# A two-layer transformer forward pass: another way through the last block's output projection, norm and store

## The chip, the cores and the metric

The kernel runs on one core of one Trainium2 chip. The metric is the device time of one execution in microseconds (us), as a median of several runs. The same program is also executed once under the hardware profiler, and that one execution is what the rows below show. The engines are named as in the profile: PE is TensorE's matrix multiplication, PEld its weight load, DVE is VectorE, ACT is ScalarE, POOL is GpSimd, SP is SyncE, which here issues the DMA transfers.

## The reference, cut to what matters

The input is 4 sequences of 2048 rows of 256 values. Two layers follow each other; the change touches the end of the second.

```
x  = x + attention(norm(x)) + gated_ffn(norm(x))            # layer 0
xn = norm(x)                                                # layer 1
q, k, v  = xn @ Wq + bq, xn @ Wk + bk, xn @ Wv + bv         # 8 heads of 64
attn     = softmax(q.k * scale over the 64 channels' heads)
state_t  = decay * state_(t-1) + (1 - decay) * attn * v_t   # a scan over the 2048 rows
out      = (q * state + sigmoid(q * aug)) @ Wo + bo         # 512 -> 256
out      = (out - mean) * rsqrt(var + 1e-6) * ln_scale + ln_bias
x        = x + out + tanh(xn @ W @ A1 @ A2 + bias)
```

## The kernel before, in words

The program has three stages: projections and gated feed-forward of layer 0, the softmax attention of layer 0 (by far the longest), and all of layer 1. The last stage works on blocks of 512 rows, four to a sequence, sixteen in all. `run_dense` runs a function `step` for each block: blocks 0 and 1 ahead of a loop, twelve blocks in a loop of three turns, and blocks 14 and 15 behind it, written out. Every engine has its own `step`, in program order; engines meet at semaphores only, and PSUM banks are handed round by counters (`Banks`). Nothing orders the work but the code of each engine.

Layer 1 is pipelined over the blocks: in the step of block c the projections and the scan of block c are computed, the output projection of block c-1 (`output2`), and the norm of block c-2. So two blocks are still unfinished when the last step ends, and what is written behind the last `run_dense` call of each engine closes them. The last block is called block 15 here, the one before it block 14. In `step` of the last block DVE scans four groups of channels in two halves (`scan_heads` with 0 and with 2; the results are tile o2, written in line 1373), with block 14's `take_output` between them. Behind the step this is left, in the kernel before:

- ACT (`output_hi`, line 882) rounds the whole of o2, 128 x 2048 values, to the short format that PE multiplies fast, into o2_hi; POOL (`output_lo`, line 1554) subtracts, which gives the rest, o2_lo. PE then multiplies o2_hi and o2_lo with the split weights: 48 matmuls of 128 x 256 (line 655), two row tiles to a PSUM bank.
- DVE (`take_output`, line 1335) halves the product and adds the bias bo into tile z2, two operations of 128 x 512, then takes mean and variance of each of the four row tiles (lines 1301 and 1304), and `roots` (lines 1314 to 1318) makes of them a scale and a shift by fifteen small operations with a drain between most of them.
- ACT (`output_normal`, line 1001) applies scale and shift to z2. POOL (`finish`, lines 1565, 1567, 1569) multiplies by ln_scale, adds ln_bias and adds the residual rows in tile xc. SP (line 585) stores xc.

There is one tile z2 for all blocks, so `take_output` waits for the counter y_ready, which POOL raises at the end of `finish` of the block before:

```
dve.wait_ge(y_ready, turn * NC + (c + OPEN))
```

In the closing code `finish` of block 14 and of block 15 stand behind each other on POOL, and block 15's behind its `output_lo`.

Of the kernel before, what the change touches and what calls it, by code (L numbers as in the profile page):

```python
# [39 lines left out]
def build(nc, a, out):  # L40
# [12 lines left out]
    with top:  # L53
        def sem(name):
            return top.enter_context(nc.semaphore(name))
# [4 lines left out]
        def allocator(stack):  # L60
# [174 lines left out]
            sem("at_full"), sem("at_hi_ready"), sem("o2_hi_ready"), sem("xn2_hi_ready"))  # L235
        o2_full = sem("o2_full")
        z2_ready, fb_ready, f2_ready, y_ready = (
            sem("z2_ready"), sem("fb_ready"), sem("f2_ready"), sem("y_ready"))
# [92 lines left out]
        def there(segment, c):  # L331

            return segment != "tail" or c < NC

        def end_phase(eng, n):
# [79 lines left out]
        def _(sp):  # L415
# [199 lines left out]
            store(TURNS, NC - 2)  # L615
            store(TURNS, NC - 1)
            for c in range(NC):
                sp.wait_ge(out_stored[c], 16 * B)


        @block.tensor
        def _(pe):
# [219 lines left out]
            def step(segment, turn, c):  # L842
# [29 lines left out]
                if c >= 1:  # L872
                    output2(banks, turn, c - 1)

            run_dense(pe, SEG3, step)
            output2(Banks(pe, ring3, "tail", TURNS), TURNS, NC - 1)


        @block.scalar
        def _(act):  # L880
# [168 lines left out]
            def output_normal(turn, c):  # L1049
                act.wait_ge(roots_ready, turn * NC + (c + 4))  # L1050
                normalise2(z2, z2, 1).then_inc(z2_ready, 1)
# [47 lines left out]
            run_dense(act, SEG3, step)  # L1099
            output_hi(TURNS, NC - 1)  # L1100
            output_normal(TURNS, NC - 2)
            output_normal(TURNS, NC - 1)


        @block.vector
        def _(dve):
# [277 lines left out]
            def step(segment, turn, c):  # L1384
# [41 lines left out]
                if c >= 1:  # L1426
                    dve.wait_ge(o2_ready, turn * NC + c)
                scan_heads(banks, turn, c, 0)
                if c >= 1:
                    take_output(banks, turn, c - 1)  # L1430
                scan_heads(banks, turn, c, 2)
                dve.drain().then_inc(o2_full, 1)
                if segment == "head" and c == 0:
                    dve.wait_ge(sums_in[2], 16)
                    v.reciprocal(last_sums[:, :], last_sums[:, :]).then_inc(recip_ready[2], 1)

            run_dense(dve, SEG3, step)
            roots([1])
            take_output(Banks(dve, ring3, "tail", TURNS), TURNS, NC - 1)
            roots([1])  # L1440


        @block.gpsimd
        def _(pool):
# [137 lines left out]
            run_dense(pool, SEG3, step)  # L1582
            output_lo(TURNS, NC - 1)
            finish(TURNS, NC - 2)
            finish(TURNS, NC - 1)

# [43 lines left out]
```

## Time and profile before

| what | us |
|---|---|
| median of 3 runs | 3516.2 |
| the runs | 3509.39 to 3516.36 |
| the profiled execution | 3513.2 |
| its span from first to last instruction | 3511.4 |
| PE busy in the span | 3378.7 (96%) |
| DVE busy | 3121.2 (89%) |
| ACT busy | 2773.2 (79%) |
| POOL busy | 1612.0 (46%) |

The busy shares are those of the whole span and come mostly from the attention stage. The change touches what happens after about 3465 us; there the chain of waits and the timelines of the engines are to be read, not the shares. In a timeline a row is a start, a length, and what ran; in square brackets stands the engine's idle time before it and what ended it. All starts count from the start of the span.

### The profile page before, as it was taken

What the parts mean: (1) busy time and instruction counts of PE and PEld (TensorE: products, weight loads), DVE (VectorE), ACT (ScalarE), POOL (GpSimd) and SP (SyncE); (2) the same over time, 40 slices, a digit from 0 to 9 for tenths busy, and PEclk for the clock granted to TensorE, in tenths of its full rate; (3) what the DMA queues carried; (4) which work ended last, traced back from release to release, by engine and by line L of the source; (5) the groups of instructions that cost most, each with busy time, mean ns of one, the idle gap of its engine ahead of it and who ended that gap; (6) DMA issues with size and microseconds to landing.
All of it is one profiled execution on the core that took longest, in us unless ns stands there. A gap on an engine that the chain in (4) does not pass through costs nothing.

```text
span 3511.4 us, 87949 instructions
## 1 busy us (share of the span) xinstructions
PE 3378.7 (96%) x29392; PEld 1815.0 (52%) x29392; DVE 3121.2 (89%) x6136; ACT 2773.2 (79%) x5222; POOL 1612.0 (46%) x2619
## 2 busy tenths in 40 slices
PE   7999799999999999999999999999999998999995
PEld 5777444444444444444444444444444446878885
DVE  7887699999899999999998999999999965878785
ACT  4555199999899998999998999989999995555553
POOL 6888344444344444344443444444444431555544
PEclk9999699999999999999999999999999999999998
DMA  4554411111112111111121111112111121112110
GB/s 152 148 152 137 108 23 25 24 24 25 24 24 37 30 23 25 24 25 24 32 35 25 24 24 25 24 25 37 30 24 24 25 63 38 51 50 72 55 55 24
DMA packets 92187, 159.53 MB, mean 45 GB/s; under 512 B 18624, under 2 KB 54944, under 8 KB 85344
## 3 DMA queue, kind: packets, MB, share of 16 engines
q1 hardware_dynamic: 91744, 153.86, 19.8%
q8 instruction: 248, 4.06, 0.5%
q14 instruction: 195, 1.60, 0.2%
HBM read 93.01 MB, written 60.82 MB: 44 GB/s over the span
## 4 chain that ended last, share of the span: by engine, by line
PE 73%; issue 7%; POOL 5%; DVE 5%; POOLq 3%; ACT 2%; DVEq 2%; DMA 1%; SPq 0%; ACTq 0%
PE psum L749 31%; PE psum L727 21%; PE psum L736 19%; POOLq L1459 3%; POOL r_cos L1460 2%; PE psum L655 1%; POOL r_sin L1458 1%; POOL x_in L1468 1%; POOL parts L1464 1%; DVE psum L1360 1%; DVE stats L1301 1%; ACT xn L1001 1%; ACT z L1001 1%; DVEq L1299 1%; ACT aw_wide L1087 0%
## 5 line engine op out<-in xcount | busy, mean ns | idle before, releaser
L1223 DVE TENSOR_REDUCE max_part<-psum 128x1 f32<-128x512 f32 x3846 | 2350.5, 678 | 91.6 <-PE psum L727 74.6
L972 ACT ACTIVATE probs<-psum 128x512 f32<-128x512 f32 x4096 | 2159.4, 604 | 216.6 <-PE psum L736 208.5
L727 PE MATMUL psum<-k_stk,q_stk 48*128 48x512 f32 x4096 | 1474.5, 455 | 31.2 <-DMA k_stk<-scratch_k 17.6
L736 PE MATMUL psum<-q_stk,k_stk 50*128 50x512 f32 x4096 | 1459.7, 451 | 2.3 <-ACT probs L972 2.3
L749 PE MATMUL psum<-probs,v_head 128*32 128x340 f32 (+3 forms) x16384 | 1210.2, 390 | 0.1
L1495 POOL TENSOR_TENSOR mx_half<-mx_copy 128x256 f32<-128x256 f32 x750 | 378.7, 505 | 1186.2 <-ACT mx_copy L882 1111.6
L727 PEld LDWEIGHTS psum<-k_stk,q_stk 48*128 48x128 f32 x4096 | 658.7, 188 | 498.1 <-issue 444.2
L736 PEld LDWEIGHTS psum<-q_stk,k_stk 50*128 50x128 f32 x4096 | 655.9, 186 | 455.9 <-ACT probs L972 435.5
L749 PEld LDWEIGHTS psum<-probs,v_head 128*32 128x32 f32 x16384 | 378.0, 109 | 489.1 <-issue 465.3
L1499 POOL TENSOR_TENSOR mx_copy<-mx_half,mx_copy 128x256 f32<-128x256 f32 x500 | 297.7, 595 | 73.5 <-issue 0.2
L1497 POOL TENSOR_SCALAR mx_half<-mx_half 128x256 f32<-128x256 f32 x750 | 233.2, 311 | 120.7 <-issue 120.7
L882 ACT ACTIVATE parts<-r_cos 128x512 fp32r<-128x512 f32 x64 | 38.5, 623 | 161.2 <-POOL r_cos L1460 161.2
L882 ACT ACTIVATE mx_copy<-psum 128x512 f32<-128x512 f32 x250 | 155.2, 621 | 0.0
L1065 ACT ACTIVATE q<-psum,col 128x512 f32<-128x512 f32 x64 | 44.1, 690 | 136.6 <-PE psum L655 136.6
L1537 POOL TENSOR_TENSOR a_raw<-a_raw,a_sum 128x1024 f32<-128x1024 f32 x16 | 38.4, 2398 | 185.7 <-DMA a_sum<-scratch_r 185.7
L1554 POOL TENSOR_TENSOR o_lo<-o,o_hi 128x2048 fp32r<-128x2048 f32 x16 | 73.7, 4604 | 64.1 <-ACT o_hi L882 64.1
L1464 POOL TENSOR_TENSOR parts<-r_cos,parts 128x512 fp32r<-128x512 f32 x64 | 81.1, 1279 | 40.6 <-ACT parts L882 40.6
L1499 POOL TENSOR_TENSOR mx_fold<-mx_half,mx_copy 128x64 f32<-128x64 f32 x250 | 79.9, 320 | 37.5 <-issue 1.5
L655 PE MATMUL psum<-w_hi_o,o_hi 128*128 128x256 f32 x256 | 74.9, 293 | 15.6 <-POOL o_lo L1554 15.6
L1458 POOL TENSOR_TENSOR r_sin<-r_sin,sin_t 128x512 f32<-128x512 f32 x64 | 82.3, 1285 | 13.3 <-DVE r_sin L1188 13.3
L1460 POOL TENSOR_TENSOR r_cos<-r_cos,r_sin 128x512 f32<-128x512 f32 x64 | 82.0, 1281 | 9.1
L655 PE MATMUL psum<-xn_hi,w_qk_hi 128*128 128x512 f32 x128 | 55.2, 431 | 25.0 <-DVE x_in L1210 18.8
(173 smaller groups left out, 3765.8 us busy)
## 6 DMA issues: line engine op xcount, KB each, us to landing
q_stk<-scratch_q SPq DMA_DIRECT2D x192, 128.0 KB, 4.3
k_stk<-scratch_k SPq DMA_DIRECT2D x192, 128.0 KB, 7.4
scratch_q<-parts SPq DMA_DIRECT2D x32, 512.0 KB, 3.6
scratch_k<-parts SPq DMA_DIRECT2D x32, 512.0 KB, 4.4
scratch_o<-o_head SPq DMA_DIRECT2D x256, 34.0 KB
x_in<-in_x SPq DMA_DIRECT2D x16, 512.0 KB, 3.8
scratch_x<-x_in SPq DMA_DIRECT2D x16, 512.0 KB, 4.5
a_raw<-scratch_o SPq DMA_DIRECT2D x32, 256.0 KB
```

Source lines behind the costliest of these rows:

```text
L655: last = mm(dst, stationary(i, k).bitcast(F32R), moving(m, k).bitcast(F32R), start=(n == 0), stop=(n == len(pairs) - 1))
L727: mm(psum[:, NST + n % NMX, :], q_stk[buffer(u)][rows, q0:q0 + P].bitcast(F32R), k_stk[buffer(u)][rows, k0:k0 + 512].bitcast(F32R), start= ...
L736: mm(psum[:, n % NST, :], k_stk[buffer(j)][rows, kt * P:(kt + 1) * P].bitcast(F32R), q_stk[buffer(j)][rows, q0:q0 + 512].bitcast(F32R), st ...
L749: last = mm(psum[32 * c:32 * c + 32, 7, q0:q1], v_head[buffer(j)][:, score_head(c), kt, :], probs[kt % NP][:, c * 512 + q0:c * 512 + q1], ...
L882: return nc.scalar.activation(dst, src, ACT.Copy)
L972: nc.scalar.activation(probs[kt % NP][:, c * 512:(c + 1) * 512], psum[:, n % NST, :], ACT.Exp, scale=HD ** -0.5).then_inc(st_free[n % NST], 1)
L1223: v.tensor_reduce(max_part[g_off % 3][:, row, chunk:chunk + 1], psum[:, NST + n % NMX, :], AX.X, ALU.max)\
L1458: g_.tensor_tensor(r_sin[j][:, :], r_sin[j][:, :], sin_t[:, c * CH:(c + 1) * CH], ALU.mult)
L1460: g_.tensor_tensor(r_cos[j][:, :], r_cos[j][:, :], r_sin[j][:, :], ALU.add).then_inc(rot_ready, 1)
L1495: g_.tensor_tensor(mx_half[:, 0:width], src[:, 0:width], src[:, width:2 * width], ALU.subtract)
L1497: g_.tensor_scalar(mx_half[:, 0:width], mx_half[:, 0:width], FLOAT_MAX, 0.0, ALU.min, ALU.max)
L1499: last = g_.tensor_tensor(dst, mx_half[:, 0:width], src[:, width:2 * width], ALU.add)
```

## The change

Only the last block is treated in a new way; all before its scan stays. (Line numbers of the changed program are some 30 to 60 higher.)

- A drain of DVE between the two halves of the last scan tells ACT that the first half of o2 is there. ACT rounds each half by itself, 128 x 1024. The rest of the first half is made by POOL, that of the second half by DVE.
- PE runs the 48 matmuls in two groups of 24: first the two channel groups of the first half for all four row tiles, then those of the second half into the same two banks, which are handed over after the second group.
- The product goes into xn2, a tile that is free by then, so DVE no longer waits for y_ready. Its norm stays on DVE: (z - mean) * ln_scale as one operation per row tile ahead of `roots`, and z * scale + x as one per row tile behind it. ln_bias is added to x by POOL beforehand. ACT and POOL have no part in the last block's norm any more.
- SP stores the last block in two halves, each after its own two row tiles, and both behind block 14's store.

```
--- before.py
+++ after.py
@@ -234,6 +234,8 @@
         at_full, at_hi_ready, o2_hi_ready, xn2_hi_ready = (
             sem("at_full"), sem("at_hi_ready"), sem("o2_hi_ready"), sem("xn2_hi_ready"))
         o2_full = sem("o2_full")
+        half_full, half_hi, half_lo = sem("half_full"), sem("half_hi"), sems("half_lo", 2)
+        bias_in_x, last_rows = sem("bias_in_x"), sem("last_rows")
         z2_ready, fb_ready, f2_ready, y_ready = (
             sem("z2_ready"), sem("fb_ready"), sem("f2_ready"), sem("y_ready"))
 
@@ -331,6 +333,10 @@
         def there(segment, c):
 
             return segment != "tail" or c < NC
+
+        def is_last_block(segment, c):
+
+            return segment == "tail" and c == NC - 1
 
         def end_phase(eng, n):
 
@@ -613,9 +619,14 @@
 
             run_dense(sp, SEG3, step)
             store(TURNS, NC - 2)
-            store(TURNS, NC - 1)
-            for c in range(NC):
+            for half in range(2):
+                sp.wait_ge(last_rows, half + 1)
+                dst = out_rows[B * S - CH + 2 * half * P:B * S - CH + 2 * (half + 1) * P, :]
+                sp.dma_start(dst.rearrange("(t p) d -> p t d", p=P), xc[NC - 1][:, 2 * half:2 * half + 2, :])\
+                    .then_inc(out_stored[NC - 1], 16)
+            for c in range(NC - 1):
                 sp.wait_ge(out_stored[c], 16 * B)
+            sp.wait_ge(out_stored[NC - 1], 16 * (B + 1))
 
 
         @block.tensor
@@ -872,8 +883,26 @@
                 if c >= 1:
                     output2(banks, turn, c - 1)
 
+            def last_output(half):
+
+                banks = Banks(pe, ring3, "tail", TURNS)
+                pe.wait_ge(half_lo[half], 1)
+                o, w = (o2_hi, o2_lo), (w_hi["o2"], w_lo["o2"])
+                for pair in range(2):
+                    item = ("wo", NC - 1, pair)
+                    dst = banks.claim(item)
+                    for i in range(2):
+                        t0 = (2 * pair + i) * P
+                        for k in (2 * half, 2 * half + 1):
+                            for n, m in ((0, 0), (0, 1), (1, 0)):
+                                last = mm(dst[:, i * D:(i + 1) * D], o[n][:, k, t0:t0 + P].bitcast(F32R), w[m][:, k, :].bitcast(F32R),
+                                          start=(k == 0 and i == 0 and n + m == 0), stop=(k == IT - 1 and n == 1), skip_group_check=True)
+                    if half == 1:
+                        last.then_inc(banks.full(item), 1)
+
             run_dense(pe, SEG3, step)
-            output2(Banks(pe, ring3, "tail", TURNS), TURNS, NC - 1)
+            for half in range(2):
+                last_output(half)
 
 
         @block.scalar
@@ -1097,9 +1126,11 @@
                     banks.arrived(("wo", c - 1, 1))
 
             run_dense(act, SEG3, step)
-            output_hi(TURNS, NC - 1)
+            for half in range(2):
+                js = slice(2 * half, 2 * half + 2)
+                act.wait_ge(half_full, half + 1)
+                copy(o2_hi[:, js, :].bitcast(F32R), o2[:, js, :]).then_inc(half_hi, 1)
             output_normal(TURNS, NC - 2)
-            output_normal(TURNS, NC - 1)
 
 
         @block.vector
@@ -1426,18 +1457,43 @@
                 if c >= 1:
                     dve.wait_ge(o2_ready, turn * NC + c)
                 scan_heads(banks, turn, c, 0)
+                if is_last_block(segment, c):
+                    dve.drain().then_inc(half_full, 1)
                 if c >= 1:
                     take_output(banks, turn, c - 1)
                 scan_heads(banks, turn, c, 2)
-                dve.drain().then_inc(o2_full, 1)
+                dve.drain().then_inc(half_full if is_last_block(segment, c) else o2_full, 1)
                 if segment == "head" and c == 0:
                     dve.wait_ge(sums_in[2], 16)
                     v.reciprocal(last_sums[:, :], last_sums[:, :]).then_inc(recip_ready[2], 1)
 
+            def last_rows_out():
+
+                banks, z, xp = Banks(dve, ring3, "tail", TURNS), xn2, xc[NC - 1]
+                for pair in range(2):
+                    item = ("wo", NC - 1, pair)
+                    src = banks.arrived(item).rearrange("p (t d) -> p t d", t=2)
+                    v.scalar_tensor_tensor(z[:, 2 * pair:2 * pair + 2, :], src, 0.5,
+                                           row_bc[:, 0:1, :].to_broadcast([P, 2, D]),
+                                           ALU.mult, ALU.add).then_inc(banks.free(item), 1)
+                moments(z, 1)
+                dve.drain()
+                for t in range(TT):
+                    v.scalar_tensor_tensor(z[:, t, :], z[:, t, :], mv2[:, 1, t, 0:1], row_bc[:, 2, :], ALU.subtract, ALU.mult)
+                dve.wait_ge(z2_ready, TURNS * NC + NC - 1)
+                roots([1])
+                dve.wait_ge(bias_in_x, 1)
+                dve.drain()
+                for half in range(2):
+                    for t in (2 * half, 2 * half + 1):
+                        v.scalar_tensor_tensor(xp[:, t, :], z[:, t, :], nt2[:, 0, 1, t:t + 1], xp[:, t, :], ALU.mult, ALU.add)
+                    dve.drain().then_inc(last_rows, 1)
+
             run_dense(dve, SEG3, step)
+            dve.wait_ge(half_hi, 2)
+            v.tensor_tensor(o2_lo[:, 2:4, :].bitcast(F32R), o2[:, 2:4, :], o2_hi[:, 2:4, :], ALU.subtract).then_inc(half_lo[1], 1)
             roots([1])
-            take_output(Banks(dve, ring3, "tail", TURNS), TURNS, NC - 1)
-            roots([1])
+            last_rows_out()
 
 
         @block.gpsimd
@@ -1580,9 +1636,12 @@
                 add_feed_forward(turn, c)
 
             run_dense(pool, SEG3, step)
-            output_lo(TURNS, NC - 1)
+            pool.wait_ge(half_hi, 1)
+            g_.tensor_tensor(o2_lo[:, 0:2, :].bitcast(F32R), o2[:, 0:2, :], o2_hi[:, 0:2, :], ALU.subtract).then_inc(half_lo[0], 1)
+            pool.drain()
+            xp = xc[NC - 1]
+            g_.tensor_tensor(xp[:, :, :], xp[:, :, :], row_bc[:, 3:4, :].to_broadcast([P, TT, D]), ALU.add).then_inc(bias_in_x, 1)
             finish(TURNS, NC - 2)
-            finish(TURNS, NC - 1)
 
 
 # ---- launch: one core; the host only lays data out ----
```

On POOL the closing code before is this (xc2 belongs to block 14, xc3 to block 15, z2 is the shared tile of the norm):

```order
L1559 TENSOR_TENSOR xc3<-xc3,f21 128x1024 [waits f2_ready]
L1554 TENSOR_TENSOR o2_lo<-o2,o2_hi 128x2048 [waits o2_hi_ready]
L1565 TENSOR_TENSOR z2<-z2,row_bc 128x1024 [waits z2_ready]
L1567 TENSOR_TENSOR z2<-z2,row_bc 128x1024
L1569 TENSOR_TENSOR xc2<-xc2,z2 128x1024
L1565 TENSOR_TENSOR z2<-z2,row_bc 128x1024 [waits z2_ready]
L1567 TENSOR_TENSOR z2<-z2,row_bc 128x1024
L1569 TENSOR_TENSOR xc3<-xc3,z2 128x1024
```

The three operations on block 15 are gone from the end of this list, the subtraction is half as long, and the addition of the bias to xc3 stands ahead of block 14's three operations. The same place now:

```order
L1615 TENSOR_TENSOR xc3<-xc3,f21 128x1024 [waits f2_ready]
L1640 TENSOR_TENSOR o2_lo<-o2,o2_hi 128x1024 [waits half_hi]
L1643 TENSOR_TENSOR xc3<-xc3,row_bc 128x1024
L1621 TENSOR_TENSOR z2<-z2,row_bc 128x1024 [waits z2_ready]
L1623 TENSOR_TENSOR z2<-z2,row_bc 128x1024
L1625 TENSOR_TENSOR xc2<-xc2,z2 128x1024
```

On DVE, from the end of the last scan (o2, the second half) on, before; the rows left out are the small ones of `roots` (mv2 holds mean and variance, nt2 scale and shift):

```order
L1373 SCALAR_TENSOR_TENSOR o2<-psum,gate2 128x512 [waits qs_ready,bank_full5]
L1314 TENSOR_SCALAR psum<-mv2 128x4
...
L1335 SCALAR_TENSOR_TENSOR z2<-psum,row_bc 128x512 [waits bank_full4,y_ready]
L1335 SCALAR_TENSOR_TENSOR z2<-psum,row_bc 128x512 [waits bank_full2]
L1301 BN_STATS stats21<-z2 128x6 x4
L1304 BN_AGGR mv2<-stats21 128x2 x4
```

Now block 14's roots stand behind a new subtraction that waits for ACT, and block 15's own roots stand between two groups of four operations whose two tensor operands both lie in SBUF:

```order
L1404 SCALAR_TENSOR_TENSOR o2<-psum,gate2 128x512 [waits qs_ready,bank_full5]
L1494 TENSOR_TENSOR o2_lo<-o2,o2_hi 128x1024 [waits half_hi]
L1345 TENSOR_SCALAR psum<-mv2 128x4
...
L1476 SCALAR_TENSOR_TENSOR xn2<-psum,row_bc 128x512 [waits bank_full4]
L1476 SCALAR_TENSOR_TENSOR xn2<-psum,row_bc 128x512 [waits bank_full2]
L1332 BN_STATS stats21<-xn2 128x6 x4
L1335 BN_AGGR mv2<-stats21 128x2 x4
L1482 SCALAR_TENSOR_TENSOR xn2<-xn2,mv2,row_bc 128x256 x4
L1345 TENSOR_SCALAR psum<-mv2 128x4 [waits z2_ready]
...
L1489 SCALAR_TENSOR_TENSOR xc3<-xn2,nt2,xc3 128x256 [waits bias_in_x]
```

The one wait for y_ready is gone there; a wait for block 14's z2_ready has come ahead of block 15's roots, and the last four operations wait for POOL's bias.

## Rows read from the trace of the kernel before

**Rows 1.** Chain that ended last, from 3470 us: start, length, what.

```profile
3477.27 1.92 ACT o_hi L882
3479.26 4.50 POOL o_lo L1554
...
3491.14 9.47 issue
...
3503.11 2.36 POOLq L1568
3505.58 2.36 POOLq L53
```

**Rows 2.** Timeline of DVE, from 3466 us: start, length, engine, line, operation, tiles, shape.

```profile
3466.36 1.28 DVE L1373 SCALAR_TENSOR_TENSOR o<-psum,gate 128x512 f32<-128x512 f32 x2
...
3475.86 1.28 DVE L1373 SCALAR_TENSOR_TENSOR o<-psum,gate 128x512 f32<-128x512 f32 x2
3477.32 0.17 DVE L1314 TENSOR_SCALAR psum<-mv 128x4 f32<-128x4 f32 x1 [0.19 <-issue]
...
3480.35 0.16 DVE L1318 TENSOR_TENSOR nt<-psum,nt 128x4 f32<-128x4 f32 x1
3491.17 0.69 DVE L1335 SCALAR_TENSOR_TENSOR z<-psum,row_bc 128x512 f32<-128x512 f32 x1 [10.66 <-POOL xc L1569]
3492.22 0.69 DVE L1335 SCALAR_TENSOR_TENSOR z<-psum,row_bc 128x512 f32<-128x512 f32 x1 [0.36 <-PE psum L655]
3493.00 1.41 DVE L1301 BATCH_NORM_STATS2 stats<-z 128x6 f32<-128x256 f32 x4
3494.47 0.38 DVE L1304 BATCH_NORM_AGGREGATE mv<-stats 128x2 f32<-128x6 f32 x4
...
3496.12 0.17 DVE L1118 TENSOR_TENSOR psum<-psum,nt 128x4 f32<-128x4 f32 x1 [0.41 <-issue]
```

**Rows 3.** Timeline of PE: end of block 14's matmuls, then block 15's.

```profile
3467.94 0.28 PE L655 MATMUL psum<-w_hi_o,o_lo 128*128 128x256 f32 x1
3483.81 0.58 PE L655 MATMUL psum<-w_hi_o,o_hi 128*128 128x256 f32 x1 [15.59 <-POOL o_lo L1554]
...
3489.11 0.32 PE L655 MATMUL psum<-w_hi_o,o_hi 128*128 128x256 f32 x1
...
3491.90 0.28 PE L655 MATMUL psum<-w_hi_o,o_lo 128*128 128x256 f32 x1
```

**Rows 4.** Windows of 1 us: busy PE, PEld, DVE, ACT, POOL, then granted clock, DMA.

```profile
3473.00:3474.00 1.00, 0.00 (x0) 0.00 (x0) 1.00 (x2) 0.00 (x0) 0.00 (x0) 0.50 0.00 0
...
3489.00:3490.00 1.00, 1.00 (x10) 1.00 (x10) 0.00 (x0) 0.00 (x0) 1.00 (x1) 0.91 0.00 0
```

**Rows 5.** Timelines of ACT and POOL in the closing code.

```profile
3498.50 2.07 ACT L1001 ACTIVATE z<-z,nt 128x256 f32<-128x256 f32 x4 [15.88 <-DVE nt L1318]
...
3465.13 2.40 POOL L1559 TENSOR_TENSOR xc<-xc,f 128x1024 f32<-128x1024 f32 x1
```

**Rows 6.** Groups by line and shape: count, busy us, mean ns of one, idle before.

```profile
L882 ACT ACTIVATE a_hi<-a_raw 128x1024 fp32r<-128x1024 f32 x16 | 16.8, 1052 | 13.2 <-POOL a_raw L1537 13.2
L1542 POOL TENSOR_TENSOR a_lo<-a_raw,a_hi 128x1024 fp32r<-128x1024 f32 x16 | 38.2, 2389 | 10.3 <-ACT a_hi L882 10.3
```

**Rows 7.** Timeline of DVE and of POOL in the first stage, same stretch.

```profile
58.73 1.66 DVE L1138 SCALAR_TENSOR_TENSOR xn<-x_in,mv,psum 128x256 f32<-128x256 f32 x4
...
57.98 1.27 POOL L1460 TENSOR_TENSOR r_cos<-r_cos,r_sin 128x512 f32<-128x512 f32 x1
```

**Rows 8.** One source line of DVE (ns min/median/max), and two rows of a timeline.

```profile
L1251 DVE TENSOR_TENSOR neg_hl<-neg_max,neg_hl x64: 160/260/455, 424.9 to 2858.3; 128x16 fp32r<-128x16 f32 x64
...
808.78 0.73 POOL L1495 TENSOR_TENSOR mx_half<-mx_copy 128x256 f32<-128x256 f32 x1 [3.67 <-ACT mx_copy L882]
809.09 0.45 DVE L1251 TENSOR_TENSOR neg_hl<-neg_max,neg_hl 128x16 fp32r<-128x16 f32 x1
```

**Rows 9.** Windows of 0.5 us in the last store; last column GB/s.

```profile
3509.00:3509.50 0.50, 0.00 (x0) 0.00 (x0) 0.00 (x0) 0.00 (x0) 0.00 (x0) 0.50 1.05 354
```

## The prediction, made before the changed kernel ran

> **What bounds the kernel now.** The change touches only what follows the last scan, so I read the end of the chain of waits first [rows 1], then the timelines of the engines that it names [rows 2, 3, 5]. The scan's second half ends on DVE at 3475.86 + 1.28 = 3477.14 us [rows 2]. From there to the end of the span at 3511.4, 34.3 us, one engine works at a time: ACT rounds (1.92), POOL subtracts (4.50, to 3483.76) [rows 1], PE multiplies from 3483.81 to 3492.18 [rows 3], DVE writes the second part of z from 3492.22 and has the moments by 3494.47 + 0.38 = 3494.85 [rows 2], its roots run to 3498.5, ACT scales until 3498.50 + 2.07 = 3500.57 [rows 5], POOL does three operations until 3505.58 + 2.36 = 3507.94 [rows 1], and the store takes the last 3.45. The longest wait in the timeline is a trap: DVE stood 10.66 us before its first z, and the row names POOL's end of block 14 at 3491.14 [rows 2]. But the second z waited for PE until 3492.22. A buffer of its own alone would move the first z and gain nothing; it is needed because PE is to end earlier.
>
> **The change part by part.** The sum goes against the profiled execution: 3513.2 us, of which the span is 3511.4; the 1.8 us around it stay. It lies 3.0 below the median of the runs shown, inside their spread of 7.0.
>
> *First half, beside other work.* o2's first half is done at 3466.36 + 1.28 = 3467.64 [rows 2]. ACT's rounding also waits for PE's last matmul of block 14, at 3468.22 [rows 3]. It takes 1.05 for 128 x 1024, POOL's subtraction 2.39 [rows 6]; POOL is free since 3467.53 [rows 5]. So PE starts its first 24 matmuls at 3471.9. At the lower clock 24 took 5.30 us before (3483.81 to 3489.11 [rows 3]), so they end by 3477.2, under DVE's second scan half; PE can start the second group at 3479.8 at the earliest, so 2.6 us of cover are left. Cost zero. POOL's new addition of the bias, 2.40 (as its operation of the same size in [rows 5]), ends near 3474.3 and is wanted after 3495. The added drain on DVE delays the rest of the scan by some 0.15, the spacing that a drain costs between the small operations of roots.
>
> *Second half, on the path.* Scan end 3477.3; ACT 3477.4 to 3478.5; DVE's subtraction. Two DVE operations of 128 x 512 take 1.28 [rows 2], so one of 128 x 1024 is put at 1.2: to 3479.8. Its bounds are half of that pair, 0.64, and POOL's 2.39. Then 24 matmuls. The granted clock was 0.50, its level of 1.2 GHz, in 3473 to 3474, after PE had stood since 3468.22, and came back to 2.4 GHz only in the window from 3489, when PE had run for over 5 us [rows 4]. PE will stand again before the second group, so I take the lower level: 5.3 plus the length of the last, end at 3485.3 instead of 3492.18, **-6.9**. At the higher level 24 take 2.9 (24 x 0.12, from 3489.11 to 3491.90 for 23 steps [rows 3]), end at 3482.9.
>
> *Block 14, pushed back.* Its roots, 3477.32 to 3480.51 before [rows 2], now queue behind the subtraction: 3479.95 to 3483.15. ACT's 2.07 then lets POOL's three operations begin at 3485.3 instead of 3483.7, spaced by 2.47 [rows 1]: 3485.3, 3487.8, 3490.3, end 3492.7. Before, nothing of DVE ran beside them but waits; now the last block's norm does.
>
> *The last block's norm.* z and the moments have their old length, so the moments stand at 3488.0. Then four new operations (z - mean) * ln_scale. Four of this shape took 1.66 in the first stage [rows 7], but with one operand in PSUM. Here both tensors lie in SBUF, and one line of the trace shows what that does beside POOL: DVE's subtraction of 128 x 16 takes 0.16 at best, 0.455 at worst; in the case shown POOL's operation ran 808.78 to 809.51, and DVE's, begun at 809.09, ended at 809.55 [rows 8]. It waited for POOL's operation to end. So the four, ready at 3488.0 when POOL's second operation (3487.8 to 3490.2) has just begun, wait 2.2 and run 3490.2 to 3491.9. By this row the sum keeps the 2.2 us.
> The Trainium skill has the same as a rule (SBUF — State Buffer, "SBUF: two separate sides"): of a DVE operation with two SBUF inputs and a GpSimd operation that reads SBUF, whichever starts first has the shared ports for its whole instruction and the other is blocked. By the rule as by the row the end is late by these 2.2 us; were there no such rule, the sum would be -13.7.
>
> I assume that the four follow each other without POOL between them, since each starts before the one ahead has ended (1.66 for four of 0.47). POOL's third operation then runs 3491.9 to 3494.2, still ahead of the last rows. Roots take 3.2 and a drain: 3495.2. The last four, 1.66 and a drain between the pairs: 3495.4 to 3497.2; POOL is done, so they run free. From the moments to the finished rows that is 9.2 where it was 3507.94 - 3494.85 = 13.1: **-3.9**.
>
> *The store.* Before, 3.45 from POOL's end to the end of the span for 512 KB, of which 1.48 are the transfer at 354 GB/s [rows 9]. The last half saves 0.74: **-0.7**. Block 14's store leaves at 3494.3, the first half at 3496.3; each is through before the next. SP holds both halves behind block 14's store, which costs nothing as long as POOL's third operation ends before 3496.3.
>
> Sum: -6.9 - 3.9 - 0.7 = -11.5, so 3513.2 - 11.5 = 3501.7; I predict 3502.
>
> Unknown prices: the subtraction -0.6 to +1.2; operations with two SBUF tensors, without POOL, between the 1.66 for four and POOL's rate of 2.39 per 1024, up to +0.7 for each of the two groups; a stall of DVE's own issue, 0.41 as in roots before [rows 2], one more or one less.
>
> **The rivals.**
> *POOL gets in between DVE's four.* If the wait is decided anew at each operation, POOL's third starts after the first of the four (3490.7), and the other three run only behind it, 3493.1 to 3494.3. Everything after is 2.4 later: gain 9.1, time 3504.1. For it: one operation of DVE waited for one whole operation of POOL [rows 8]; against it: DVE's next one is there before the last has ended. By the skill's words, "whole instruction" (same page and section), this is the literal reading.
> *No meeting.* With PE at the higher clock, or a cheaper subtraction, the four come during POOL's first operation, start at 3487.7 and push POOL's third against the last four: gain 12.6. With no wait at all 13.7. Time 3499.5 to 3500.6. Against it: the clock row, and the waits of line 1251 in nearly all of its 64 executions (median 0.26 against 0.16).
> *DVE's scan pays for POOL's new work.* POOL is now busy for 4.8 us (3469.4 to 3474.3) beside scan operations that had the time to themselves. If each stood for POOL, the scan ends 4.8 later: gain 6.7, time 3506.5, within 0.2% of before. Against it: the scan reads PSUM and one SBUF tensor, and operations of that kind kept their 1.66 for four with POOL at work beside them [rows 7].
> *Slower: stalls of issue in the long loop.* The new code shifts what the engines fetch; a stall costs 0.41 [rows 2]. If the attention stage's 64 units took one more such stall on the path in every second unit, 28 x 0.41 = 11.5 would eat the gain; at one in each, 64 x 0.41 = 26, it ends at 3528. Against it: the instructions added all stand behind that loop on their engines.
> That the change doesn't hide the first half: it could end 2.6 us later than worked out before it cost anything.
>
> **How the numbers follow.** What a measurement of this kernel can tell from no change is about 0.2%, 7 us. Forecast 0.44, POOL in between 0.22, no meeting 0.18: together 0.84 for faster by over 0.2%. The scan that pays, 0.12, is no change; stalls, 0.04, slower. The cases' own bounds, with the unknown prices, are gains of 7 to 14.5, or 3498.7 to 3506.2 on the profiled execution's level; the runs before lay from 3.8 below to 3.2 above it. So 3495 to 3509.
>
> **What would show it.** In the changed profile: PE's first group starts before the last scan ends, its second some 2.5 us after it, at granted clock 0.50; block 14's three POOL operations begin after DVE's new subtraction and its roots. The step that I am least sure of is the wait: one of the four (z - mean) * ln_scale is longer than 0.47 and ends, or starts, with an operation of POOL, and a gap opens between POOL's second and third. If the second group ends well after 3485, the subtraction or the clock was priced wrong; if the last four operations are long too, POOL was later than I think. A span less than 7 us shorter, or a longer attention stage, makes the prediction wrong.

## The result, and the profile after

The changed kernel took 3504.3 us (median of 7 runs, 3499.89 to 3507.76), the kernel before 3516.1 in the same session (median of 7, 3509.39 to 3516.85). The ratio is 0.9969, with a 95% interval of 0.9958 to 0.9980: faster by 7 to 15 us. The time forecast was 3502, the range 3495 to 3509.

The spans of two single profiles can't be set against each other here. The last scan ended at 3477.14 in the profile of before and at 3481.30 in that of after, though all that the change adds on DVE ahead of it is a drain; over the twelve profiles of this study it ended anywhere from 3471.6 to 3488.0. So all that follows counts from the end of the last scan (the end of DVE's second pair of operations that write o2) to the end of the span, called the tail. It was 34.3 us before; after it is 3505.4 - 3481.30 = 24.1, in a second profile 24.1 again. That is 10.2 less; with the 0.19 that the new drain costs ahead of it, 10.0 in all, where the sum had 11.5.

The timeline of DVE after, as in [rows 2] (start, length, engine, line, operation, tiles, shape; in brackets the idle time before it and what ended that):

```profile
3471.82 1.29 DVE L1366 SCALAR_TENSOR_TENSOR z<-psum,row_bc 128x512 f32<-128x512 f32 x2 [0.20 <-issue]
...
3480.02 1.28 DVE L1404 SCALAR_TENSOR_TENSOR o<-psum,gate 128x512 f32<-128x512 f32 x2
3482.47 1.23 DVE L1494 TENSOR_TENSOR o_lo<-o,o_hi 128x1024 fp32r<-128x1024 f32 x1 [1.17 <-ACT o_hi L911]
...
3488.42 0.69 DVE L1476 SCALAR_TENSOR_TENSOR xn<-psum,row_bc 128x512 f32<-128x512 f32 x1 [0.83 <-PE psum L898]
...
3490.68 0.38 DVE L1335 BATCH_NORM_AGGREGATE mv<-stats 128x2 f32<-128x6 f32 x4
3491.15 6.02 DVE L1482 SCALAR_TENSOR_TENSOR xn<-xn,mv,row_bc 128x256 f32<-128x256 f32 x4
...
3497.63 0.17 DVE L1346 TENSOR_SCALAR psum<-mv 128x4 f32<-128x4 f32 x1 [0.22 <-issue]
...
3500.88 1.88 DVE L1489 SCALAR_TENSOR_TENSOR xc<-xn,nt,xc 128x256 f32<-128x256 f32 x4
```

Two rows have the same shape, four operations of 128 x 256 with two tensors in SBUF: line 1489 takes 1.88 for four with a drain between the pairs, line 1482 takes 6.02. No bracket shows a wait; it lies inside the operations. In narrow windows of the same timeline the four stand one by one:

```profile
3491.15 0.65 DVE L1482 SCALAR_TENSOR_TENSOR xn<-xn,mv,row_bc 128x256 f32<-128x256 f32 x1
3491.73 2.56 DVE L1482 SCALAR_TENSOR_TENSOR xn<-xn,mv,row_bc 128x256 f32<-128x256 f32 x1
3494.21 2.56 DVE L1482 SCALAR_TENSOR_TENSOR xn<-xn,mv,row_bc 128x256 f32<-128x256 f32 x1
3496.69 0.47 DVE L1482 SCALAR_TENSOR_TENSOR xn<-xn,mv,row_bc 128x256 f32<-128x256 f32 x1
```

The timeline of POOL over the same stretch, which is `finish` of block 14 and ahead of it the new bias:

```profile
3475.85 2.38 POOL L1643 TENSOR_TENSOR xc<-xc,row_bc 128x1024 f32<-128x1024 f32 x1 [0.16 <-issue]
3489.18 2.34 POOL L1621 TENSOR_TENSOR z<-z,row_bc 128x1024 f32<-128x1024 f32 x1 [10.95 <-ACT z L1030]
3491.67 2.34 POOL L1623 TENSOR_TENSOR z<-z,row_bc 128x1024 f32<-128x1024 f32 x1
3494.15 2.34 POOL L1625 TENSOR_TENSOR xc<-xc,z 128x1024 f32<-128x1024 f32 x1
```

POOL's three end at 3491.52, 3494.01 and 3496.49; DVE's first three end at 3491.80, 3494.29 and 3496.77, each 0.28 later. POOL's follow each other in steps of 2.48 as they did before (2.47 [rows 1]): DVE waits, POOL does not. The fourth of DVE meets no POOL and takes 0.47.

PE after, as in [rows 3], and then windows of 1 us, as in [rows 4] (busy PE, PEld, DVE, ACT, POOL, granted clock, DMA share, GB/s):

```profile
3475.75 0.58 PE L898 MATMUL psum<-w_hi_o,o_hi 128*128 128x256 f32 x1 [3.56 <-POOL o_lo L1640]
...
3483.75 0.39 PE L898 MATMUL psum<-w_hi_o,o_hi 128*128 128x256 f32 x1 [2.53 <-DVE o_lo L1494]
```

```profile
3480.00:3481.00 1.00, 1.00 (x6) 0.94 (x5) 1.00 (x3) 0.00 (x0) 0.00 (x0) 0.50 0.00 0
...
3483.00:3484.00 1.00, 0.25 (x2) 0.25 (x3) 0.91 (x3) 0.00 (x0) 0.00 (x0) 1.00 0.00 0
3484.00:3485.00 1.00, 1.00 (x8) 1.00 (x8) 0.70 (x6) 0.00 (x0) 0.00 (x0) 0.74 0.00 0
3485.00:3486.00 1.00, 1.00 (x7) 1.00 (x6) 0.70 (x5) 0.00 (x0) 0.00 (x0) 0.50 0.00 0
```

The first group ran at 0.50 (1.2 GHz) and hidden, the second started at 1.00 (2.4 GHz) and fell to 0.50 when it had run for less than 1 us. The end of the chain of waits, which answers [rows 1] (start, length, what):

```profile
3481.38 1.06 ACT o_hi L911
3482.47 1.24 DVE o_lo L1494
3483.75 4.65 PE psum L898 x24
...
3491.15 0.65 DVE xn L1482
3491.80 2.48 DVEq L1342
3494.29 2.88 DVE xn L1482 x2
```

ACT's scaling and POOL's three operations of block 15 are gone from it. It puts 2.48 us of the long stretch down to DVE's sequencer (DVEq), where the rows above show POOL.

### The profile page after: what moved, and what is told of

The parts are those of the page before. It is cut to its first block, busy times and chain, and to the rows that moved or that the text cites. A ratio compares the mean times of both kernels' runs of the same rounds, so it can differ in the third digit from the quotient of the medians.

```text
span 3505.4 us, 87958 instructions
## 1 busy us (share of the span) xinstructions
PE 3385.0 (97%) x29392; PEld 1816.6 (52%) x29392; DVE 3130.4 (89%) x6145; ACT 2771.5 (79%) x5219; POOL 1609.4 (46%) x2617
## 4 chain that ended last, share of the span: by engine, by line
PE 73%; issue 7%; DVE 5%; POOL 5%; POOLq 3%; DVEq 2%; ACT 2%; DMA 1%; SPq 0%; ACTq 0%
PE psum L760 32%; PE psum L738 21%; PE psum L747 19%; POOLq L1515 3%; POOL r_cos L1516 2%; PE psum L666 1%; POOL r_sin L1514 1%; POOL x_in L1524 1%; POOL parts L1520 1%; DVE stats L1332 1%; DVE psum L1391 1%; ACT xn L1030 1%; ACT z L1030 1%; DVEq L1330 1%; DVE qk L1422 1%
## 5 line engine op out<-in xcount | busy, mean ns | idle before, releaser
L911 ACT ACTIVATE o_hi<-o 128x2048 fp32r<-128x2048 f32 (+1 forms) x17 | 30.9, 1816 | 57.1 <-DVEq L1465 51.5
```

The source lines that it names most:

```text
L911: return nc.scalar.activation(dst, src, ACT.Copy)
```

## The experiments

Theory: the tail is shorter by what the sum says, except that three of DVE's four operations with two SBUF tensors waited for an operation of POOL to end, 6.02 - 1.67 = 4.35 us in all (1.67 is measured below). Rivals: the four are long for another reason (cold code, bank or register traffic); or they are covered by something else that ends late; and, on the attribution, the halves or the new norm alone bring the gain. Single times scatter as the scan's end does, and the kernel before itself took 3511.05 (median of 9) beside some of these kernels and 3518.67 (one run) beside others, so each verdict rests on a tail. Where two tails stand in a row, each is from a profile of its own; the others rest on one profile. Moments and tail count from the end of the last scan.

| kernel | tail | moments of block 15 | time (runs) |
|---|---|---|---|
| before | 34.3 | +17.7 | 3516.1 (7) |
| own buffer only | 33.6 | +17.0 | 3516.06 (1) |
| halves only | 35.0 | +18.5 | 3508.39 (1) |
| norm only | 27.7 | +17.7 | 3503.60 (1) |
| changed kernel | 24.1, 24.1 | +9.8, +9.8 | 3504.30 (7), 3504.38 (6) |
| one store | 25.3 | +10.6 | 3501.68 (1) |
| POOL later | 24.7 | +10.6 | 3511.47 (1) |
| POOL with less work | 20.0 | +9.7 | 3495.85 (1) |
| z in PSUM | 20.2, 20.1 | +9.5, +9.8 | 3498.55 (5), 3499.30 (6) |
| z in PSUM, PE kept busy | 20.1 | +8.8 | 3499.48 (1) |

### z in PSUM

DVE's operations on the last block write z back into the PSUM banks of the product, so each has one operand there; POOL's work is unchanged.

```diff
...
-                    v.scalar_tensor_tensor(z[:, 2 * pair:2 * pair + 2, :], src, 0.5,
+                    v.scalar_tensor_tensor(src, src, 0.5,
...
-                    v.scalar_tensor_tensor(z[:, t, :], z[:, t, :], mv2[:, 1, t, 0:1], row_bc[:, 2, :], ALU.subtract, ALU.mult)
+                    v.scalar_tensor_tensor(z[t], z[t], mv2[:, 1, t, 0:1], row_bc[:, 2, :], ALU.subtract, ALU.mult)
...
```

> z of the last block stays in its two PSUM banks, so the four operations with ln_scale and the last four each read one tensor from SBUF and one from PSUM. Measured from the end of the last scan to the end of the span, the changed kernel has 24.1 us. Theory (DVE waits at the shared SBUF ports for one POOL operation per instruction of its own): the four take 1.7 us instead of 6.0, and the tail is 24.1 - 4.3 = 19.8 us; timed, about 14.5 us below the kernel before. Rival (the four are long for another cause, such as the drain, the broadcast or ln_scale itself): they stay at 6.0 and the tail at 24.

Timelines of DVE and of POOL of this kernel:

```profile
3490.93 1.67 DVE L1488 SCALAR_TENSOR_TENSOR psum<-psum,mv,row_bc 128x256 f32<-128x256 f32 x4
...
3496.32 1.87 DVE L1495 SCALAR_TENSOR_TENSOR xc<-psum,nt,xc 128x256 f32<-128x256 f32 x4
```

```profile
3489.20 2.34 POOL L1627 TENSOR_TENSOR z<-z,row_bc 128x1024 f32<-128x1024 f32 x1 [10.94 <-ACT z L1030]
3491.68 2.34 POOL L1629 TENSOR_TENSOR z<-z,row_bc 128x1024 f32<-128x1024 f32 x1
```

The same four take 1.67 instead of 6.02 with POOL's operations at the same places beside them. Operation, shape and the neighbour are the same; what differs is that z is read from PSUM and written back there. (Which of the two it is, the rows of PE kept busy below tell.) The tail is 20.2, 3.9 shorter: 4.35 from the four, 0.2 from PE, and 0.66 given back at the end, where block 14's store now leaves just ahead of the halves (3.3 from the last rows to the end, not 2.64). The expectation had 19.8, and 14.5 us below the kernel before in the medians; they are 12.5 apart.

### POOL with less work

Of POOL's three operations on block 14 only the last is left, so block 14's rows come out without ln_scale and ln_bias.

```diff
-            finish(TURNS, NC - 2)
+            pool.wait_ge(z2_ready, TURNS * NC + NC - 1)
+            xq = xc[NC - 2]
+            g_.tensor_tensor(xq[:, :, :], xq[:, :, :], z2[:, :, :], ALU.add).then_inc(y_ready, 1)
```

> The changed kernel with POOL's first two operations on block 14 (times ln_scale, plus ln_bias) left out, so block 14's rows lack scale and bias; POOL has one operation of 2.3 us there instead of three. Theory of the ports: the first of DVE's four may wait for the end of that one, the other three run free, together under 2.2 us, tail near 20.1 us. Rival (two tensors in SBUF are dear by themselves): four times 1.5, 6 us, tail 24.1.

Timelines of POOL and of DVE:

```profile
3481.90 2.35 POOL L1646 TENSOR_TENSOR xc<-xc,z 128x1024 f32<-128x1024 f32 x1 [10.97 <-ACT z L1030]
```

```profile
3483.86 0.67 DVE L1482 SCALAR_TENSOR_TENSOR xn<-xn,mv,row_bc 128x256 f32<-128x256 f32 x1
```

POOL's only operation ends at 3484.25, DVE's first of the four at 3484.53, again 0.28 later; the other three take 0.47 each. Tail 20.0.

### POOL later

`finish` of block 14 begins only after DVE's four.

```diff
...
-                    v.scalar_tensor_tensor(z[:, t, :], z[:, t, :], mv2[:, 1, t, 0:1], row_bc[:, 2, :], ALU.subtract, ALU.mult)
+                    last = v.scalar_tensor_tensor(z[:, t, :], z[:, t, :], mv2[:, 1, t, 0:1], row_bc[:, 2, :], ALU.subtract, ALU.mult)
+                last.then_inc(scaled, 1)
...
+            pool.wait_ge(scaled, 1)
```

> Nothing is left out: POOL begins its three operations on block 14 only when DVE's four are done. Theory of the ports: the four take 1.7 us and end 11.5 us after the scan; POOL's three then run to 18.9, and now the last four meet them: the first waits for POOL's second operation to end at 16.4, the second for the third at 18.9, end near 22.8 us. Rival (POOL's operations are pushed back by DVE's as much as the other way round): the last four end near 17.2, POOL's third near 19.9, tail about 20.5 to 22.

Timelines of DVE (line 1490 is the last four, one of them also shown alone) and of POOL:

```profile
3495.65 1.67 DVE L1482 SCALAR_TENSOR_TENSOR xn<-xn,mv,row_bc 128x256 f32<-128x256 f32 x4
...
3501.07 4.92 DVE L1490 SCALAR_TENSOR_TENSOR xc<-xn,nt,xc 128x256 f32<-128x256 f32 x4
```

```profile
3502.43 2.56 DVE L1490 SCALAR_TENSOR_TENSOR xc<-xn,nt,xc 128x256 f32<-128x256 f32 x1
```

```profile
3499.89 2.34 POOL L1624 TENSOR_TENSOR z<-z,row_bc 128x1024 f32<-128x1024 f32 x1
3502.36 2.34 POOL L1626 TENSOR_TENSOR xc<-xc,z 128x1024 f32<-128x1024 f32 x1
```

The wait moved with POOL: line 1482 is free, with both tensors in SBUF (1.67), and now two of the last four pay, 4.92 for the four instead of 1.88. The tail missed the expectation by 1.9: PE's second group ran at 1.2 GHz for its whole length (5.5 us, not 4.65), and block 14's store left right ahead of the halves, which put the end 3.7 behind the last rows instead of 2.64.

### Halves only

The projection in halves; norm, buffer and store as before.

```diff
...
-            last_rows_out()
+            take_output(Banks(dve, ring3, "tail", TURNS), TURNS, NC - 1)
+            roots([1])
...
+            finish(TURNS, NC - 1)
...
```

> Only the output projection in halves; norm by ACT and POOL in the shared tile, and one store, as in the kernel before. From the end of the last scan: PE ends at 7.1 us instead of 15.0, but block 14's roots come later, its POOL operations end at 15.2, and only then may DVE write z: moments 18.5, roots 22.1, ACT 24.2, POOL 31.6, end 35.0, no gain against 34.3. Rival (the halves bring their own 8 us whatever stands behind them): 26.4.

Timeline of DVE:

```profile
3486.82 1.29 DVE L1362 SCALAR_TENSOR_TENSOR z<-psum,row_bc 128x512 f32<-128x512 f32 x2 [9.53 <-POOL xc L1600]
```

PE was through at 3479.5, and z waited another 7.3 for POOL's end of block 14, which the subtraction on DVE had also pushed back. The halves alone lose 0.7.

### Own buffer only

The kernel before with a second tile for z of the last block, and nothing else.

```diff
...
-            take_output(Banks(dve, ring3, "tail", TURNS), TURNS, NC - 1)
+            banks = Banks(dve, ring3, "tail", TURNS)
+            for pair in range(2):
...
+                v.scalar_tensor_tensor(xn2[:, 2 * pair:2 * pair + 2, :], src, 0.5,
...
+            moments(xn2, 1)
...
-            finish(TURNS, NC - 1)
+            zp, xp = xn2, xc[NC - 1]
...
```

> The kernel before with one thing altered: z of the last block has a buffer of its own, so DVE's first z no longer waits for POOL's end of block 14. Everything else, the norm by ACT and POOL too, as before. Times from the end of the last scan. Theory (the second z waits for PE's last matmul anyway): the first z starts about 4.8 us earlier, when PE has filled its bank, the second z where it was, tail 34.3, no gain. Rival (the longest wait of the timeline, 10.66 us on POOL's end of block 14, is on the path): a gain of several us, up to 10.66, so a tail down to 23.6.

Timeline of DVE:

```profile
3492.18 0.69 DVE L1444 SCALAR_TENSOR_TENSOR xn<-psum,row_bc 128x512 f32<-128x512 f32 x1 [8.08 <-PE psum L655]
3495.06 0.69 DVE L1444 SCALAR_TENSOR_TENSOR xn<-psum,row_bc 128x512 f32<-128x512 f32 x1 [2.18 <-PE psum L655]
```

Both z's now wait for PE. The tail is 0.7 shorter, all of it PE's: 7.6 us for the 48 matmuls where before had 8.4. The rival, a gain of up to 10.66, falls. In my expectation the first z was wrong: it came 2.6 us earlier (+11.5 against +14.0), not 4.8: its bank is full only after 24 matmuls, and these took 4.75 us, the first 17 of them at 1.2 GHz (one every 0.21 us, then every 0.12).

### Norm only

The new norm, buffer, bias and stores, but the projection whole as before.

```diff
...
-            for half in range(2):
-                last_output(half)
+            output2(Banks(pe, ring3, "tail", TURNS), TURNS, NC - 1)
...
```

> Only the second part of the change: the projection of the last block stays whole as before (ACT rounds all of it, POOL subtracts all of it, 48 matmuls in the old order), the new norm on DVE, its own buffer, the bias ahead and the store in two stay. Times from the end of the last scan; the kernel before had 34.3, the changed one 24.1. Theory (the two parts add up, and DVE's two-SBUF operations wait only where POOL runs beside them): PE ends at +15.0 as before, the second z at +15.8, the moments at +17.7. POOL does its subtraction to +6.6, the bias to +9.1 and the finish of block 14 to about +16.6, so it is through before the four (z - mean) * ln_scale, and these run free, 0.48 each and about 1.7 in all, to +19.5; roots to +23.0, the last four to +24.9, the end at +27.6. Rival (all of the gain hangs on the halves, and the norm's parts are hidden without them): about +34.

Timelines of DVE and of POOL:

```profile
3491.81 1.67 DVE L1458 SCALAR_TENSOR_TENSOR xn<-xn,mv,row_bc 128x256 f32<-128x256 f32 x4
```

```profile
3488.26 2.36 POOL L1599 TENSOR_TENSOR xc<-xc,z 128x1024 f32<-128x1024 f32 x1
```

POOL is done at 3490.62, before the four, and they run free. Tail 27.7, as expected. So the norm gives 6.6 alone and 10.9 on top of the halves (35.0 to 24.1); the halves lose 0.7 alone and give 3.6 on top of the norm (27.7 to 24.1). They bring the moments 7.9 earlier (+17.7 to +9.8), and 4.35 of that goes back to POOL.

### One store

The last block's rows leave in one transfer of 512 KB instead of two of 256 KB.

```diff
-            for half in range(2):
-                sp.wait_ge(last_rows, half + 1)
-                dst = out_rows[B * S - CH + 2 * half * P:B * S - CH + 2 * (half + 1) * P, :]
...
+            sp.wait_ge(last_rows, 2)
+            dst = out_rows[B * S - CH:B * S, :]
...
```

> The changed kernel with the last block's rows stored by one transfer of 512 KB behind the last rows instead of two of 256 KB. Times from the end of the last scan. Theory: only the length of the last transfer changes, 512 KB instead of 256 KB at 354 GB/s, so 0.74 us more: the end 3.4 instead of 2.64 behind the last rows. Rival: the fixed part of a store rules, and the first half costs what it saves, so 2.64 as in the changed kernel.

Timelines of DVE and of POOL:

```profile
3485.23 5.55 DVE L1480 SCALAR_TENSOR_TENSOR xn<-xn,mv,row_bc 128x256 f32<-128x256 f32 x4
...
3494.50 1.88 DVE L1487 SCALAR_TENSOR_TENSOR xc<-xn,nt,xc 128x256 f32<-128x256 f32 x4
```

```profile
3484.89 2.34 POOL L1621 TENSOR_TENSOR z<-z,row_bc 128x1024 f32<-128x1024 f32 x1
3487.38 2.34 POOL L1623 TENSOR_TENSOR xc<-xc,z 128x1024 f32<-128x1024 f32 x1
```

From 3496.38, the last rows, to the end of the span at 3499.8 it is 3.42, against 2.64 with two stores: 0.8 for the half. The other 0.4 of this tail: PE's second group, all at 1.2 GHz, brought the moments 0.9 later, and the four, which then met two of POOL's operations and not three, took 5.55 instead of 6.02.

That makes this run the prediction's own case: PE at the lower clock, the moments at +10.6 (predicted +10.7), POOL's second operation just begun when the four are ready. One by one they take 2.28, 2.56, 0.47 and 0.47, and the first two end 0.28 behind POOL's second and third (3487.23 and 3489.72). From the moments to the end of the four it is 5.6 us; the sum had 3.9, and the rival with POOL in between 6.3.

### z in PSUM, PE kept busy

Matmuls whose result is not used run ahead of both groups, so that PE does not stand.

```diff
...
+                    for _ in range((28, 38)[half]):
+                        mm(psum[:, 0, 0:D], w_hi["q"][:, 0, 0:P].bitcast(F32R), w_hi["o2"][:, 0, :].bitcast(F32R), start=True, stop=True)
...
```

> The variant with z of the last block in PSUM (tail 20.2 from the end of the last scan), with matmuls whose result is not used ahead of each of the two groups of the last projection, 28 and 38 of them, so that PE does not stand in the two gaps. Theory (the granted clock falls because PE stands before the group, and at 2.4 GHz the 24 matmuls of the second group take 2.9 us): group 2 runs at a granted clock of 1.00 in about 2.9 instead of 4.4 us; but DVE has block 14's roots until about +6.3, so the second z comes only some 0.7 us earlier, and the tail is about 19.5. Rival 1 (the clock is on the path in full): 1.5 us, tail 18.7. Rival 2 (the clock does not go by PE's own standing): group 2 stays at 4.4 or more, tail 20.2 or above.

Windows of 1 us, and the timelines of DVE, of POOL and of SP:

```profile
3478.00:3479.00 1.00, 1.00 (x11) 1.00 (x10) 0.32 (x1) 0.65 (x1) 0.00 (x0) 1.00 0.00 0
...
3481.00:3482.00 1.00, 1.00 (x11) 1.00 (x10) 0.70 (x5) 0.00 (x0) 0.00 (x0) 1.00 0.00 0
```

```profile
3483.12 1.29 DVE L1479 SCALAR_TENSOR_TENSOR psum<-psum,row_bc 128x512 f32<-128x512 f32 x2
...
3491.82 1.87 DVE L1498 SCALAR_TENSOR_TENSOR xc<-psum,nt,xc 128x256 f32<-128x256 f32 x4
```

```profile
3490.35 2.34 POOL L1634 TENSOR_TENSOR xc<-xc,z 128x1024 f32<-128x1024 f32 x1
```

```profile
3492.72 0.37 SPq L591 DMA_DIRECT2D out_x<-xc  x1
3493.13 1.54 SPq L625 DMA_DIRECT2D out_x<-xc  x2
```

The clock stayed at 1.00, group 2 took 3.1 us instead of 4.4, and z started straight behind block 14's roots: the moments and the last rows came 0.7 earlier, as the theory said. The tail did not (20.1 against 20.2). DVE's last rows stood at 3493.69 and the span ended 3.9 later: block 14's store was issued at 3492.72, when POOL had ended, and the halves go out behind it, 1 MB in a row. In this version POOL's `finish` of block 14 and the stores set the end; that was not in the expectation, which had a tail of 19.5.

These rows also tell input from output. The last four, line 1498, write to SBUF and read one tensor there; the first two of them began at 3491.82 and 3492.22, while POOL's third ran to 3492.69, and took 0.48 each. So it is the second input from SBUF that meets POOL, not the place of the result.

### The changed kernel and z in PSUM again, side by side

> The changed kernel as it is, timed beside the variant with z of the last block in PSUM and in the same session. Theory: some 11 us below the kernel before, a tail from the end of the last scan of about 24 (24.1 in its first profile; up to 0.9 more where PE's second group runs at the lower clock for its whole length).

> The variant with z of the last block in its two PSUM banks, as before, in the same session as the changed kernel. Theory (each of DVE's four waited for one operation of POOL, and that is gone): 3.9 us shorter in the tail than the changed kernel (20.2 against 24.1), so about 4 us in the medians, as far as the scatter of single runs, about 7 us, lets medians of five tell. Rival (the four are covered by something else that ends late): medians within 1 us of each other.

Tails 24.1 and 20.1: the 4.0 repeats. The medians of six are 3504.38 (3497.5 to 3513.9) and 3499.30 (3494.66 to 3508.36), 5.1 apart, with ranges that overlap; against the kernel before in that session the ratios are 0.9964 [0.9952, 0.9976] and 0.9961 [0.9947, 0.9975]. So both are faster than the kernel before, and the tail of z in PSUM is shorter by 4 in each of two profiles; that its time is lower too, these runs do not settle.

## Why the prediction came out as it did

Each step by its end, from the end of the scan:

| step | predicted | measured |
|---|---|---|
| second group starts | +2.5 | +2.45 |
| second group ends | +8.0 | +7.1 |
| moments | +10.7 | +9.8 |
| the four end | +14.6 | +15.9 |
| last rows | +19.9 | +21.5 |
| end of span | +22.6 | +24.1 |

**What held.** The first group was hidden, by 2.5 us (2.6 predicted). DVE's subtraction took 1.23 (1.2). Block 14's three operations on POOL began at +7.9 (+8.0). The last four ran free. The half store saved 0.8 (0.7). The longest wait row was a trap, as own buffer only shows, and the buffer is what the halves need, as halves only shows. The reading of line 1251 in [rows 8], that nearly all of its 64 executions waited for POOL, is borne out by the whole trace: 62 of them overlap one operation of POOL and end 0.03 us after it. (Each waited for the rest of that operation, not for a whole one, as the first rival has it.) The new drain costs the scan 0.19 (0.15).

**The step that failed** is the assumption that the four follow each other without POOL between them. Each of the three that met POOL waited until the end of one of its operations: from the moments to the end of the four 6.1 us, not 3.9, so 2.2 lost. The wait itself was foreseen from [rows 8], but not as it fell: the first of the four came while POOL's first operation still ran and waited 0.2, where the sum had 2.2 for POOL's second; the second and third then waited 2.1 each. That the wait is decided anew at every operation was the rival given 0.22, and the rows of the four show just that. z in PSUM, POOL with less work and POOL later settle the cause: it goes with the place of an operand, and with POOL's operations in number and in time. That the rival's price of 2.4 is so near the 2.2 is in part luck: in the case that it was worked out for, which came in the run with one store, the loss was 1.7 (5.6 less 3.9). The rival let DVE push POOL's third operation back, and the prediction's sign for the wait was a gap between POOL's second and third; neither came, the step stayed 2.48.

**The term that was mis-sized** is the second group of matmuls: 4.65 us from first start to last end, not 5.5, since the clock was at 2.4 GHz when it began: 0.9 gained. The prediction took the lower level because PE would stand before the group; it stood 2.53 us, and the group began at 1.00 all the same. This is not a constant of the kernel. In four of the eight profiles with the two groups the first took 5.4 to 5.5, PE then stood 2.5, and the second took 4.6; in the other four the first took 4.6, PE stood 3.4, and the second began at 1.2 GHz and took 5.5 three times and 4.4 once. Kept busy it ran at 1.00 all through. The rest, 0.3, is one stall of issue of 0.22 in the new roots and small change. In sum 22.6 + 2.2 - 0.9 + 0.3 - 0.1 = 24.1.

**The other rivals.** No meeting: half of its condition came, as PE's partly higher clock brought the four while POOL's first operation still ran; but they did not then run on ahead of POOL's second, and met POOL three times. The scan that pays for POOL's new work: no; the two pairs of operations on o2 lie 9.69 apart in the changed kernel and 9.50 before, and the 0.19 is the drain. The loop's stalls: no sign beyond the scatter; the scan's end lies anywhere within 16 us over the twelve profiles, with the kernel before inside that range, and two profiles of the changed kernel alone are 6.7 apart. (The prediction's sum for these stalls is off: every second of 64 units is 32 x 0.41 = 13.1; 28 is the number that would eat the gain.)

**The time.** Tail and drain gained 10.0 where the sum had 11.5; the medians are 11.8 apart, with an interval of 7 to 15, so the runs can't tell these three numbers from each other. The 2.3 us between the forecast and the median fit the level that the sum started at: 11.5 less than the median of 3516.1 would have been 3504.6, and the profiled execution lay 3 lower. That the forecast came so near is in part luck, as the 2.2 lost to POOL and the 0.9 gained from the clock partly cancel, and neither was in the sum.

**The Trainium skill** says (SBUF — State Buffer, "SBUF: two separate sides") that of a DVE operation with two SBUF inputs and a GpSimd operation that reads SBUF, the one that starts first has the shared pair "for the whole instruction" and the other is blocked. The traces agree on who waits, and that each of DVE's operations is held until POOL's has ended: POOL's next operation begins 0.15 after its last has ended (3491.67 against 3491.52), DVE's next 0.21 after (3491.73), so POOL's is first each time. The prediction read the rule for a run of four as one thing; by its words it holds for each. That the order of these starts decides it was not tested by a run: POOL was there first in every wait on record. Nor do the rows tell who has the ports where two records overlap: DVE's first ends at 3491.80, 0.13 after POOL's second has begun, and that one kept its 2.34.

## What to carry to other kernels

Before giving DVE work beside POOL, count DVE's operations with two SBUF tensors and POOL's that overlap them, and price the meeting per instruction: each of DVE's can wait for nearly a whole one of POOL's, so several short ones can lose more than one long one would (no run here tried one long one). Where a value comes from PE anyway, leaving it in its PSUM bank took the wait away at no cost to the operations themselves, here where nothing else wanted the bank. Moving POOL moved the wait to the next operations of this kind; norm only shows that it is gone where POOL is through before them. And where single profiles scatter by more than the change is worth, measure from the last common event to the end, and take two changes apart both ways, for here the halves lost 0.7 alone and gave 3.6 on top of the norm.

## What the runs showed of the hardware that was not expected

- In these runs only DVE paid: its operations went from 0.47 to 2.56 us, while POOL's kept 2.34 and their step of 2.48. POOL's operation had begun first each time; what happens when DVE's begins first and is not itself held up, no run shows.
- A DVE operation that waited ended 0.28 us after POOL's in all eleven cases on record (three in each of two profiles of the changed kernel, two in one store, two in POOL later, one in POOL with less work); an undisturbed one takes 0.47. The one of 128 x 16 in [rows 8] ended 0.03 after POOL's, so what is left to do behind the wait seems to go by its size, as far as two sizes tell.
- The profile books the wait as busy time of DVE, with no bracket and no releaser, and the chain books part of it to DVE's sequencer. It shows only as the longest of a group that should be even (472, 1606 and 2561 ns as least, median and most of line 1482).
- PE's clock did not fall at the same place in each execution. After a gap of 2.5 us the second group began at 2.4 GHz in four profiles, after one of 3.4 at 1.2 GHz in four others, and the gap itself was set by how fast the first group had run; between these eight the second group took 4.4 to 5.5 us, which by itself moved the last block's moments, where PE set them, between +9.5 and +10.6.
